# Exponents of an attention-like layer from one product with the running maxima laid along one partition

## The chip, the cores and the metric
One core of one Trainium2 chip. The metric is device time of one execution in microseconds (us), the median of the runs. PE is TensorE's matmul side, DVE is VectorE, ACT is ScalarE, POOL is GpSimd, SP is SyncE, which here only issues DMAs.

## The reference
x and the context are 8 batches of 256 tokens by 128. First layer: attention with 8 heads of 16, causal, with decay gates; second layer: a mixture of experts. The part that matters here, of each batch and head:

```
ig, fg = gate_in @ igate_w.T + igate_b, gate_in @ fgate_w.T + fgate_b    # gate_in = [q, k, v]
log_f_cum = cumsum(log_sigmoid(fg))
log_D = where(ltr, log_f_cum[s] - log_f_cum[t] + ig[t], -inf)
max_log_D = max(log_D, axis=-1)
D = exp(log_D - max_log_D)
C = (q @ k.T / sqrt(16)) * D
normalizer = max(abs(sum(C)), exp(-max_log_D))
h = (C / (normalizer + 1e-6)) @ v           # then a norm over each head, times norm_w; x = x + h
x = x + shared_experts(ln(x)) + top_4_of_16_experts(ln(x))
```

With G[t] = ig[t] - log_f_cum[t] and M[s] = the running maximum of G, the exponent is G[t] - M[s]: a row of G spread over all s, less a row of M spread over all t.

## The kernel before
**Tiling.** The 8 batches are taken in 4 pairs; a unit is one batch with 4 of its 8 heads, so a pair i has 4 units, 4i to 4i+3, and there are 16. A slot v of each engine's program works on several units at once; r is v modulo 4. Slots 0 to 15 are the attention half (about 14 to 88 us of the span), the slots after them the experts. All engines run orders that are written out by hand in loops over v, and wait on semaphores.

**Rows of a pair.** `gates(i)` on PE makes the gate projections in PSUM, `take_gates(i)` on ACT turns them into a softplus in four operations (L606 to L612), `gate_rows(i)` on DVE makes the scans: nF (L1200), Grow (L1205) and Mrow (L1208). Batch 0's 8 heads lie on partitions 0 to 7, batch 1's on 32 to 39. `high_rows(i)` on ACT rounds G and -M to the short matmul type (Gst, Mst on partitions 0 to 39), and DVE puts the remainders on partitions 64 to 103 (L1212, L1217); it also makes FM = M + F for the exponentials of rows (L1220). `token_factors(i)` and `query_factors(i)` on ACT and `turn_rows(i)` on PE bring row factors into PSUM, `read_rows(i)` and `weigh_values(b)` on DVE read them (L1241, L1243, L1256), and `make_state(b)` on PE waits for that (L937).

**Exponents of a unit, E(u).** `exponents(u)` adds two kinds of products in pE (128 x 4 heads x 2 tiles x 128): G as the stationary operand against `sel`, a matrix that picks one row for each head (L902, 4 matmuls of 256 columns), and `sel` as the stationary operand against -M (L906, 4 of 256). ACT's `decay(u)` takes the exponential (L644), POOL's `causal(u)` zeroes what is above the diagonal (L469), DVE's `weigh(u)` multiplies by the query-key products in pQK (L1265), PE's `heads(u)` multiplies with the values (L958 to L966). `products(u)` (L925) writes pQK and waits until `weigh(u-1)` has read it. pE is single too: E(u) waits for the exponential of u-1.

**PE's order in a slot:** exponents(v+1), make_state (v even), turn_queries (r = 0), turn_heads (v odd), gates(i+1) (r = 1), heads(v-1), products(v+1), turn_rows(i+1) (r = 3), then steps of the router. At a pair's start three dense products without use (HOLD, L895) stand ahead of E.
**ACT's:** decay(v+1), take_gates(i+1) (r = 1), take_heads(v-1), take_queries (r = 0), first_norm (r = 3), high_rows, query_factors, token_factors (r = 2), then square_heads, head_rstd, router steps and copies of weights.
**DVE's:** weigh(v), weigh_values, gate_rows(i+1) (r = 2), mask_state, head_variance, normalizers and scale_heads (v odd), read_rows (r = 3), centre_values (r = 1).
**POOL's:** causal(v+1), finish(b) (v odd), steps of weights and router.

Of the kernel before, what the change touches and what calls it, by code (L numbers as in the profile page):

```python
# [55 lines left out]
F_STEP, G_STEP, M_STEP, NEGC_STEP, SUM_STEP, GATE_STEPS = 1, 2, 3, 4, 5, 5  # L56
# [5 lines left out]
def build(nc, x, ctx_rows, ctx_cols, consts, up_w, down_w, out):  # L62
    with ExitStack() as stack:
# [15 lines left out]
        spares = sb("spares", [P, 8 * PTOK])  # L79
# [8 lines left out]
        sel = sb("sel", [P, ROWS, P], F32R)  # L88
# [78 lines left out]
        selflat = sel[:, :, :].rearrange("p r s -> p (r s)")  # L167
# [5 lines left out]
        yT = [spare(4 + k) for k in range(2)]  # L173
        res = [spare(6 + k) for k in range(2)]
        gact_hi = [selflat[:, k * PTOK:(k + 1) * PTOK] for k in range(3)]
        gact_lo = [selflat[:, 3 * PTOK:4 * PTOK], Gst[:, :, :].rearrange("p i s -> p (i s)"),
# [12 lines left out]
        def gelu_bank(n):  # L189
            return pQK[:, 2 * (n % 2):2 * (n % 2) + 2, :, :].rearrange("p h k s -> p (h k s)")  # L190

# [62 lines left out]
        split_ready = sem("split_ready")  # L254
        row_exps = sem("row_exps")
# [85 lines left out]
        WARM_UP, WARM_GATES, HOLD = 5, 3, 3  # L341
# [39 lines left out]
        def _(sp):  # L381
# [73 lines left out]
        def _(pool):  # L455
# [67 lines left out]
            def low_gact(n):  # L523
# [4 lines left out]

            nc.gpsimd.memset(keys[:, :, 0:PTOK], 0.0).then_inc(keys_zeroed, 1)
# [10 lines left out]
            nc.gpsimd.tensor_copy(sel[:, :, :], selrow[:, :, :].rearrange("p b h -> p (b h)").unsqueeze(2).to_broadcast(  # L540
                [P, ROWS, P])).then_inc(sel_ready, 1)
            second_pair_norm()
            causal(0)
            for v in range(SLOTS):
# [22 lines left out]
        def _(act_e):  # L567
# [46 lines left out]
            def high_rows(i):  # L614

                act_e.wait_ge(gate_steps, GATE_STEPS * i + G_STEP)
                if i == 0:
                    act_e.wait_ge(pool_consts, 1)
                if i >= 2:
                    act_e.wait_ge(E_in_psum, 4 * (i - 1))  # L620
                nc.scalar.activation(Gst[0:SPAN, i % 2, :], Grow[:, :], ACT.Copy).then_inc(split_hi, 1)
                act_e.wait_ge(gate_steps, GATE_STEPS * i + M_STEP)
                nc.scalar.activation(Mst[0:SPAN, i % 2, :], Mrow[:, :], ACT.Copy, scale=-1.0).then_inc(split_hi, 1)

            def token_factors(i):

                act_e.wait_ge(gate_steps, GATE_STEPS * i + NEGC_STEP)
# [3 lines left out]
                act_e.wait_ge(gate_steps, GATE_STEPS * i + SUM_STEP)  # L631
# [8 lines left out]
            def decay(u):  # L640
                act_e.wait_ge(E_in_psum, u + 1)
                if u >= 2:
                    act_e.wait_ge(C_ready, u - 1)
                nc.scalar.activation(D[:, u % 2, :, :, :].rearrange("p h k s -> p (h k s)"),  # L644
                                     pE[:, :, :, :].rearrange("p h k s -> p (h k s)"), ACT.Exp).then_inc(exp_done, 1)
# [124 lines left out]
            for v in range(SLOTS):  # L770
# [15 lines left out]
                if r == 1 and i + 1 < PAIRS:  # L786
                    take_gates(i + 1)
                if 1 <= v < UNITS:
                    take_heads(v - 1)
                if r == 0 and 1 <= i and i + 1 < PAIRS:  # L790
                    take_queries(i + 1)
# [46 lines left out]
        def _(pe):  # L838
# [48 lines left out]
            def exponents(u):  # L887
# [5 lines left out]
                if bb == 0 and q == 0 and i:  # L893
                    for _ in range(HOLD):
                        nc.tensor.matmul(up_bank(0), sel[:, 0, :], selflat[:, 0:PTOK], start=True, stop=True)  # L895
                if u == 0:
                    pe.wait_ge(sel_ready, 1)
                pe.wait_ge(split_G, i + 1)
# [676 lines left out]
```

## Time and profile before

| | |
|---|---|
| median of 3 runs | 160.47 us (157.88 to 162.35) |
| the profiled execution | 157.9 us, its span 156.1 us |
| PE, DVE, ACT, POOL busy | 145.3, 102.7, 106.4, 99.7 us |
| mean granted clock of PE | 0.989 of full |
| operations shown | 16 units; E of 8 matmuls each |

A busy PE is not PE at its peak, since matmuls are pipelined; times of start are from the span's start. The difference between span and execution, 1.8 us, lies outside the kernel's instructions.

### The profile page before, as it was taken

Reading aid. Unit: us, or ns where it says so; the run is one execution under the profiler, and the core shown is the slowest. Engines: PE = TensorE matmul, PEld = TensorE weight load, DVE = VectorE, ACT = ScalarE, POOL = GpSimd, SP = SyncE. Lnnn points to the kernel's source line nnn. Section 1 sums busy time; section 2 is a strip of 40 time slices with the busy share of each in tenths; the row PEclk is TensorE's granted clock in tenths of the full one; section 3 lists DMA queues with packets and bytes.
Section 4 is the critical chain, followed back from the end, with each engine's and each line's share of the span. In section 5 each row is a group of like instructions: output and inputs, shape, how many; then the busy total and the mean of one; then the engine's idle time right before and its main releaser. Section 6 shows DMA issues by size and latency. Waiting matters only on the chain.

```text
span 156.1 us, 3588 instructions
## 1 busy us (share of the span) xinstructions
PE 145.3 (93%) x1216; PEld 102.1 (65%) x1216; DVE 102.7 (66%) x323; ACT 106.4 (68%) x223; POOL 99.7 (64%) x101
## 2 busy tenths in 40 slices
PE   6999889999999999899998988999989999999981
PEld 3354667777776777678775764556657788887741
DVE  2568996958999689787974569562495337653601
ACT  3255738585677878985659593579988968868700
POOL 8747523222460828739779899458956898977900
PEclk9999999999999999997899999999999999999999
DMA  5999980000000000000003991697002892998202
GB/s 107 282 243 342 249 222 17 4 2 0 4 0 0 4 0 4 0 6 0 0 6 91 227 220 22 152 224 164 0 0 49 225 232 58 241 227 207 67 0 67
DMA packets 13234, 15.48 MB, mean 99 GB/s; under 512 B 1488, under 2 KB 7648, under 8 KB 13216
## 3 DMA queue, kind: packets, MB, share of 16 engines
q1 hardware_dynamic: 12848, 14.82, 38.3%
q10 hardware_dynamic: 368, 0.43, 1.5%
q8 instruction: 10, 0.16, 0.5%
q14 instruction: 8, 0.07, 0.2%
HBM read 14.07 MB, written 1.18 MB: 98 GB/s over the span
## 4 chain that ended last, share of the span: by engine, by line
PE 65%; DVE 11%; ACT 10%; POOL 6%; issue 6%; DVEq 0%; ACTq 0%; POOLq 0%
PE pQK L925 8%; PE pE L1097 5%; PE pE L902 5%; PE pE L906 4%; POOL hrstd L499 4%; PE pH L962 3%; PE pH L966 3%; ACT x2hat L675 3%; PE pT L1070 3%; PE pH L958 2%; PE pE L1039 2%; DVE Mrow L1208 2%; PE pT L1071 2%; PE pT L1072 2%; PE pE L1041 2%
## 5 line engine op out<-in xcount | busy, mean ns | idle before, releaser
L469 POOL TENSOR_SCALAR_AFFINE_SELECT D<-D 128x1024 f32<-128x1024 f32 x16 | 18.3, 1141 | 27.8 <-ACT D L644 27.8
L1265 DVE TENSOR_TENSOR C<-pQK,D 128x1024 f32<-128x1024 f32 x16 | 19.5, 1218 | 4.5 <-PE pQK L925 2.7
L644 ACT ACTIVATE D<-pE 128x1024 f32<-128x1024 f32 x16 | 16.3, 1018 | 6.6 <-PE pE L906 6.5
L925 PE MATMUL pQK<-qT,keys 32*128 32x128 f32 x256 | 18.6, 283 | 1.0 <-DVE C L1265 1.0
L731 ACT ACTIVATE sel<-spares 128x512 fp32r<-128x512 f32 x27 | 16.9, 627 | 3.5 <-PE pT L1072 1.2
L925 PEld LDWEIGHTS pQK<-qT,keys 32*128 32x128 f32 x256 | 15.5, 186 | 4.4 <-issue 4.4
L526 POOL TENSOR_TENSOR Mst<-spares,sel 128x512 fp32r<-128x512 f32 x9 | 11.6, 1293 | 5.2 <-ACT sel L731 5.2
L1402 DVE TENSOR_TENSOR spares<-pQK,laid 128x512 f32<-128x512 f32 x12 | 8.1, 686 | 7.7 <-ACT pQK L721 7.7
L721 ACT ACTIVATE pQK<-pE 128x512 f32<-128x512 f32 x21 | 12.3, 584 | 1.1 <-DVE spares L1402 1.1
L902 PE MATMUL pE<-sel,Gst 128*128 128x256 f32 x64 | 11.8, 308 | 0.6 <-DVE Gst L1212 0.3
L526 POOL TENSOR_TENSOR sel<-spares,sel 128x512 fp32r<-128x512 f32 x9 | 11.6, 1290 | 0.9 <-ACT sel L731 0.8
L526 POOL TENSOR_TENSOR Gst<-spares,sel 128x512 fp32r<-128x512 f32 x9 | 11.6, 1288 | 0.8 <-ACT sel L731 0.7
L1039 PE MATMUL pE<-x2hi,up_hi 128*128 128x512 f32 x24 | 11.0, 458 | 0.9 <-ACT spares L721 0.4
L906 PE MATMUL pE<-Mst,sel 128*128 128x256 f32 x64 | 11.0, 295 | 0.0
L902 PEld LDWEIGHTS pE<-sel,Gst 128*128 128x128 f32 x64 | 8.8, 193 | 3.3 <-DVE Gst L1212 1.1
L1402 DVE TENSOR_TENSOR spares<-pQK,keys 128x512 f32<-128x512 f32 x8 | 5.5, 690 | 6.3 <-ACT pQK L721 6.3
L651 ACT ACTIVATE hT<-pH 128x256 f32<-128x256 f32 x16 | 6.1, 380 | 5.1 <-PE pH L966 4.8
L1041 PE MATMUL pE<-x2hi,up_lo 128*128 128x512 f32 x24 | 9.5, 395 | 0.0
L1040 PE MATMUL pE<-x2lo,up_hi 128*128 128x512 f32 x24 | 9.5, 394 | 0.0
L906 PEld LDWEIGHTS pE<-Mst,sel 128*128 128x128 f32 x64 | 9.1, 197 | 0.4 <-DVE Mst L1217 0.2
L1097 PE MATMUL pE<-D 128*128 128x512 f32 x10 | 7.3, 901 | 1.5 <-DVE D L1417 1.5
L675 ACT ACTIVATE x2hat<-x_sb,shift,rstd 128x128 f32<-128x128 f32 x16 | 6.8, 484 | 1.7 <-DVE shift L1327 1.7
(208 smaller groups left out, 372.2 us busy)
## 6 DMA issues: line engine op xcount, KB each, us to landing
laid<-gate_rows_hbm SPq DMA_DIRECT2D x12, 256.0 KB, 6.2
keys<-gate_rows_hbm SPq DMA_DIRECT2D x8, 256.0 KB, 5.3
x_sb<-x SPq DMA_DIRECT2D x4, 256.0 KB, 5.0
ctxT<-ctx_cols SPq DMA_DIRECT2D x4, 256.0 KB, 4.9
ctx_sb<-ctx_rows SPq DMA_DIRECT2D x4, 256.0 KB, 5.6
ctxT<-gate_rows_hbm SPq DMA_DIRECT2D x4, 256.0 KB, 4.7
D<-gate_rows_hbm SPq DMA_DIRECT2D x4, 256.0 KB, 4.4
C<-gate_rows_hbm SPq DMA_DIRECT2D x4, 256.0 KB, 6.6
```

The source lines that it names most:

```text
L469: nc.gpsimd.affine_select(out=d, in_=d, pattern=[[0, UHEADS * TILES], [1, P]], compare_op=ALU.is_ge, fill=0.0, base=0, channel_multiplier= ...
L526: nc.gpsimd.tensor_tensor(gact_lo[n % 3], gact[n % 4], gact_hi[n % 3].bitcast(F32), ALU.subtract).then_inc(gact_lo_ready, 1)
L644: nc.scalar.activation(D[:, u % 2, :, :, :].rearrange("p h k s -> p (h k s)"), pE[:, :, :, :].rearrange("p h k s -> p (h k s)"), ACT.Exp). ...
L731: nc.scalar.activation(gact_hi[n % 3], gact[n % 4], ACT.Copy).then_inc(gact_hi_ready, 1)
L902: nc.tensor.matmul(pE[:, 2 * half:2 * half + 2, k, :], Gst[:, i % 2, k * P:(k + 1) * P], sel[:, r:r + 2, :], start=(k == 0), stop=False, s ...
L906: last = nc.tensor.matmul(pE[:, j, :, :], sel[:, bb * HEADS + q * UHEADS + j, :], Mst[:, i % 2, :], start=False, stop=True, skip_group_che ...
L925: last = nc.tensor.matmul(pQK[:, 2 * group + e, k, :], keys[rows, e, a + k * P:a + (k + 1) * P], qT[rows, i % 2, t:t + P], start=True, sto ...
L1039: nc.tensor.matmul(up_bank(n), up_hi[:, w], x2hi[:, t], start=True, stop=False)
L1041: nc.tensor.matmul(up_bank(n), up_lo[:, w], x2hi[:, t], start=False, stop=True).then_inc(up_in_psum, 1)
L1097: nc.tensor.matmul(up_bank(0), zeros[:, 0:P], zeros, start=True, stop=True)
L1265: nc.vector.tensor_tensor(C[:, u % 2, :, :, :].rearrange(flat), pQK[:, :, :, :].rearrange(flat), D[:, u % 2, :, :, :].rearrange(flat), ALU ...
L1402: nc.vector.tensor_tensor(gact[n % 4], gelu_bank(n), laid_gates(g, c), ALU.mult).then_inc(gact_ready, 1)
```

## The change
Pair 1 (i = 0) keeps its form. For pairs 2 to 4:

- `fan` takes the place of `sel`: [128, 2 batches, 8 heads, 2 tiles, 128], 16 KB a partition instead of 8. POOL fills it in two copies, one at the start as before and one in slot 0.
- Partitions 40 and 41 of `fan` receive the maxima of all 8 heads of both batches, high and low halves, by four DMAs a pair on SP's queue (`lay_maxima`), after the pair before has made its last exponents. Partitions 40 and 41 of Gst hold -1. So one product with Gst as the stationary operand gives G - M: a unit's exponents are two matmuls of 512 columns (`laid_exponents`), and pE is written tile by tile, head by head; ACT reads it in that order.
- The low halves and FM move from DVE to POOL (`late_splits` in slot r = 1, `late_sums` in r = 2); one `finish` in two moves from r = 1 to r = 2.
- The chain of rows moves one slot forward: PE's gates(i+1) to the end of slot r = 0 (gates(1) into slot 0, ahead of products(1)), take_gates to the end of ACT's slot r = 0, gate_rows and high_rows to r = 1; centre_values goes to r = 2, take_queries ahead of take_heads.
- HOLD becomes six products of 256 columns. Dense products within units exist in the code (`KEEP_FROM`), but from unit 16 on, so there are none.
- yT and res of the experts lie in vx instead of spares.

```
-F_STEP, G_STEP, M_STEP, NEGC_STEP, SUM_STEP, GATE_STEPS = 1, 2, 3, 4, 5, 5
+F_STEP, G_STEP, M_STEP, NEGC_STEP, SUM_STEP = 1, 2, 3, 4, 5
+LAID_FROM = 1
+GATE_BASE = [0, 5, 9, 13]
+HIGH_ROW, LOW_ROW = 40, 41
...
+            def lay_maxima(i):
+                def lay(first, to):
+                    for bb in range(2):
+                        here = slice(first + LO * bb, first + LO * bb + HEADS)
+                        sp.dma_start(fan[to:to + 1, bb, :, :, :].rearrange("p h k s -> p h (k s)").bitcast(F32),
+                                     Mst[here, i % 2, :].bitcast(F32)).then_inc(maxima_laid[i], 16)
+                sp.wait_ge(E_in_psum, 4 * i)
+                sp.wait_ge(sel_ready, 2)
+                sp.wait_ge(split_hi, 2 * i + 2)
+                lay(0, HIGH_ROW)
+                sp.wait_ge(late_split_M, i - LAID_FROM + 1)
+                lay(ROW_LO, LOW_ROW)
...
+            def late_splits(i):
+                pool.wait_ge(D_ready, 4 * i - 1)
+                pool.wait_ge(split_hi, 2 * i + 1)
+                nc.gpsimd.tensor_tensor(Gst[ROW_LO:BOTH, i % 2, :], Grow[:, :], Gst[0:SPAN, i % 2, :].bitcast(F32),
+                                        ALU.subtract).then_inc(late_split_G, 1)
+                pool.wait_ge(split_hi, 2 * i + 2)
+                nc.gpsimd.tensor_tensor(Mst[ROW_LO:BOTH, i % 2, :], Mrow[:, :], Mst[0:SPAN, i % 2, :].bitcast(F32),
+                                        ALU.subtract).then_inc(late_split_M, 1)
+            def late_sums(i):
+                pool.wait_ge(gate_steps, GATE_BASE[i] + M_STEP)
+                nc.gpsimd.tensor_tensor(FM[:, :], Mrow[:, :], nF[:, :], ALU.subtract).then_inc(late_sum, 1)
+            def fan_out(k):
+                nc.gpsimd.tensor_copy(fan[:, :, :, k, :],
+                                      selrow[:, :, :].unsqueeze(3).to_broadcast([P, 2, HEADS, P])).then_inc(sel_ready, 1)
...
-                if v % 2 == 1 and 5 <= v < UNITS:
+                if r == 1 and i + 1 < PAIRS:
+                    late_splits(i + 1)
+                    pool.wait_ge(late_split_M, i + 2 - LAID_FROM)
+                if r == 2 and i + 1 < PAIRS:
+                    if i:
+                        finish((v - 6) // 2)
+                    late_sums(i + 1)
+                elif v % 2 == 1 and 5 <= v < UNITS and not (r == 1 and i + 1 < PAIRS):
                     finish((v - 5) // 2)
+                if v == 0:
+                    fan_out(1)
...
+                if r == 1 and i + 1 < PAIRS:          # ACT
+                    high_rows(i + 1)
                 if r == 2 and i + 1 < PAIRS:
-                    high_rows(i + 1)
                     query_factors(i + 1)
                     token_factors(i + 1)
...
+                if r == 0 and i + 1 < PAIRS:
+                    take_gates(i + 1)
...
-                    for _ in range(HOLD):
-                        nc.tensor.matmul(up_bank(0), sel[:, 0, :], selflat[:, 0:PTOK], start=True, stop=True)
+                    for _ in range(2 * HOLD):
+                        dense(i - 1)
...
+            def laid_exponents(u, b, q, i, bb):
+                pe.wait_ge(late_split_G, i - LAID_FROM + 1)
+                pe.wait_ge(late_split_M, i - LAID_FROM + 1)
+                for _ in range(2 if u >= KEEP_FROM else 0):
+                    dense(i)
+                pe.wait_ge(maxima_laid[i], 16 * 4)
+                for k in range(TILES):
+                    last = nc.tensor.matmul(pE_tiles[:, k, :, :], Gst[:, i % 2, k * P:(k + 1) * P],
+                                            fan[:, bb, q * UHEADS:(q + 1) * UHEADS, k, :], start=True, stop=True)
+                last.then_inc(E_in_psum, 1)
...
-                if r == 1 and i + 1 < PAIRS:
-                    gates(i + 1)
+                if v == 0:
+                    gates(1)
                 if 1 <= v <= UNITS:
                     heads(v - 1)
                 if v + 1 < UNITS:
                     products(v + 1)
+                if r == 0 and 1 <= i and i + 1 < PAIRS:
+                    gates(i + 1)
...
+                if i > LAID_FROM:                      # gate_rows, ahead of the first scan
+                    dve.wait_ge(row_exps, i)
...
+                if i >= LAID_FROM:                     # gate_rows, after Mrow
+                    dve.wait_ge(gate_steps, base + M_STEP)
+                    nc.vector.tensor_scalar(negc[:, :], Mrow[:, P - 1:P], -1.0, None, ALU.mult).then_inc(gate_steps, 1)
+                    return
...
+            nc.vector.memset(Gst[32:64, :, :].bitcast(F32), -1.0).then_inc(minus_ones, 1)
             gate_rows(0)
...
-                if r == 2 and i + 1 < PAIRS:
+                if r == 1 and i + 1 < PAIRS:
                     gate_rows(i + 1)
...
-                if r == 1 and i + 1 < PAIRS:
+                if r == 2 and i + 1 < PAIRS:
                     centre_values(i + 1)
```

## Rows read from the trace of the kernel before

**Rows 1.** The page: busy time and share of each engine.
```profile
PE 145.3 (93%) x1216; PEld 102.1 (65%) x1216; DVE 102.7 (66%) x323; ACT 106.4 (68%) x223; POOL 99.7 (64%) x101
```
**Rows 2.** PE in order of time, 38 to 57 us: start, us, line, operation.
```profile
38.57 0.73 PE L902 MATMUL pE<-sel,Gst 128*128 128x256 f32 x4
...
40.14 0.64 PE L860 MATMUL pS<-ctxT,gwc 128*32 128x256 f32 x8
...
41.03 0.40 PE L958 MATMUL pH<-C,vx 128*32 128x128 f32 x8
...
43.17 0.75 PE L902 MATMUL pE<-sel,Gst 128*128 128x256 f32 x4
...
45.46 1.16 PE L925 MATMUL pQK<-qT,keys 32*128 32x128 f32 x16
46.55 0.97 PE L895 MATMUL pE<-sel 128*128 128x512 f32 x3
...
48.87 0.60 PE L979 MATMUL pT<-cst,hT 128*128 128x128 f32 x4
...
52.37 0.71 PE L902 MATMUL pE<-sel,Gst 128*128 128x256 f32 x4
...
53.59 0.27 PE L937 MATMUL pH<-vw,ctx_sb 128*32 128x36 f32 x8
...
56.54 0.73 PE L902 MATMUL pE<-sel,Gst 128*128 128x256 f32 x4
```
**Rows 3.** DVE, ACT and POOL in order of time, 40 to 47 us.
```profile
40.25 0.18 DVE L1284 SCALAR_TENSOR_TENSOR nrm<-pT,tokq 128x16 f32<-128x16 f32 x1
...
40.95 0.42 DVE L1299 TENSOR_TENSOR hc<-pT,rinv 128x256 f32<-128x256 f32 x1
...
41.28 0.47 ACT L606 ACTIVATE soft<-pS,gbias 40x256 f32<-40x256 f32 x1 [0.45 <-PE pS L865]
...
42.57 0.51 ACT L612 ACTIVATE soft<-soft,one 40x256 f32<-40x256 f32 x1
...
43.29 1.22 DVE L1265 TENSOR_TENSOR C<-pQK,D 128x1024 f32<-128x1024 f32 x1 [0.16 <-PE pQK L925]
...
44.43 1.02 ACT L644 ACTIVATE D<-pE 128x1024 f32<-128x1024 f32 x1 [0.21 <-PE pE L906]
...
44.50 0.68 DVE L1200 TENSOR_TENSOR_SCAN nF<-below,soft 40x256 f32<-40x256 f32 x1
...
45.21 0.48 DVE L1205 SCALAR_TENSOR_TENSOR Grow<-pS,gbias,nF 40x256 f32<-40x256 f32 x1
...
45.52 1.09 POOL L469 TENSOR_SCALAR_AFFINE_SELECT D<-D 128x1024 f32<-128x1024 f32 x1 [0.99 <-ACT D L644]
...
45.72 1.43 DVE L1208 TENSOR_TENSOR_SCAN Mrow<-Grow 40x256 f32<-40x256 f32 x1
```
**Rows 4.** PE in order of time: the dense products of the pair 4.
```profile
65.42 0.94 PE L895 MATMUL pE<-sel 128*128 128x512 f32 x3
66.19 0.63 PE L902 MATMUL pE<-sel,Gst 128*128 128x256 f32 x4
```
**Rows 5.** PE in order of time, products(1), with PE's idle time before it.
```profile
19.96 1.16 PE L925 MATMUL pQK<-qT,keys 32*128 32x128 f32 x16 [0.99 <-DVE C L1265]
```
**Rows 6.** DMA issues: count, KB each, median us from issue to landing.
```profile
keys<-ctx_cols SPq DMA_DIRECT2D x28, 32.0 KB, 3.7
...
gate_rows_hbm<-gate_rows_sb SPq DMA_DIRECT2D x4, 32.0 KB, 1.6
```
**Rows 7.** POOL's L483, of finish: ns min/median/max, first and last start.
```profile
L483 POOL TENSOR_TENSOR y<-y,cst x7: 729/741/1262, 42.7 to 93.0; 128x256 f32<-128x256 f32 x7
```
**Rows 8.** Windows of PE (us, busy, granted clock, DMA), and PE around them.
```profile
72.00:73.00 1.00, 1.00 (x7) 0.50 0.00 0
```
```profile
71.64 1.02 PE L902 MATMUL pE<-sel,Gst 128*128 128x256 f32 x4
...
76.43 0.73 PE L902 MATMUL pE<-sel,Gst 128*128 128x256 f32 x4
```

More of the change, by code:

```diff
@@ L172, in build @@
         gact = [spare(k) for k in range(4)]
[L173 to L176, printed above, removed]
+        yT = [vx[:, 0, 2 * k:2 * k + 2, :, :].rearrange("p t h v -> p (t h v)") for k in range(2)]
+        res = [vx[:, 1, 2 * k:2 * k + 2, :, :].rearrange("p t h v -> p (t h v)") for k in range(2)]
+        gact_hi = [fan_flat[:, k * PTOK:(k + 1) * PTOK] for k in range(3)]
+        gact_lo = [fan_flat[:, 3 * PTOK:4 * PTOK], Gst[:, :, :].rearrange("p i s -> p (i s)"),
                    Mst[:, :, :].rearrange("p i s -> p (i s)")]
@@ L254, in build @@
         split_ready = sem("split_ready")
+        late_split_G = sem("late_split_G")
+        late_split_M = sem("late_split_M")
+        late_sum = sem("late_sum")
+        minus_ones = sem("minus_ones")
+        maxima_laid = [sem(f"maxima_laid{i}") for i in range(PAIRS)]
         row_exps = sem("row_exps")
@@ L419, in _ @@
                 load_keys(i)
+            def lay_maxima(i):
[10 more added lines that the diff above has]
+                lay(ROW_LO, LOW_ROW)
+            for i in range(LAID_FROM, PAIRS):
+                lay_maxima(i)
             def store(g, tiles):
@@ L539, in _ @@
             pool.wait_ge(dve_consts, 3)
-            nc.gpsimd.tensor_copy(sel[:, :, :], selrow[:, :, :].rearrange("p b h -> p (b h)").unsqueeze(2).to_broadcast(
-                [P, ROWS, P])).then_inc(sel_ready, 1)
+            fan_out(0)
             second_pair_norm()
@@ L621, in high_rows @@
                 nc.scalar.activation(Gst[0:SPAN, i % 2, :], Grow[:, :], ACT.Copy).then_inc(split_hi, 1)
-                act_e.wait_ge(gate_steps, GATE_STEPS * i + M_STEP)
-                nc.scalar.activation(Mst[0:SPAN, i % 2, :], Mrow[:, :], ACT.Copy, scale=-1.0).then_inc(split_hi, 1)
+                act_e.wait_ge(gate_steps, GATE_BASE[i] + M_STEP)
+                nc.scalar.activation(Mst[0:SPAN, i % 2, :], Mrow[:, :], ACT.Copy,
+                                     scale=-1.0 if i < LAID_FROM else 1.0).then_inc(split_hi, 1)
             def token_factors(i):
-                act_e.wait_ge(gate_steps, GATE_STEPS * i + NEGC_STEP)
+                act_e.wait_ge(gate_steps, GATE_BASE[i] + NEGC_STEP)
                 if i:
@@ L643, in decay @@
                     act_e.wait_ge(C_ready, u - 1)
[L644 to L645 removed]
+                if u < 4 * LAID_FROM:
+                    nc.scalar.activation(D[:, u % 2, :, :, :].rearrange("p h k s -> p (h k s)"),
+                                         pE[:, :, :, :].rearrange("p h k s -> p (h k s)"), ACT.Exp).then_inc(exp_done, 1)
+                else:
+                    nc.scalar.activation(D[:, u % 2, :, :, :], pE_tiles.rearrange("p k h s -> p h k s"), ACT.Exp
+                                         ).then_inc(exp_done, 1)
             def take_heads(u):
@@ L900, in exponents, with dense @@
                     for half in range(2):
-                        r = bb * HEADS + q * UHEADS + 2 * half
+                        h0 = q * UHEADS + 2 * half
                         nc.tensor.matmul(pE[:, 2 * half:2 * half + 2, k, :], Gst[:, i % 2, k * P:(k + 1) * P],
-                                         sel[:, r:r + 2, :], start=(k == 0), stop=False, skip_group_check=True)
+                                         fan[:, bb, h0:h0 + 2, 0, :], start=(k == 0), stop=False, skip_group_check=True)
                 pe.wait_ge(split_ready, i + 1)
                 for j in range(UHEADS):
-                    last = nc.tensor.matmul(pE[:, j, :, :], sel[:, bb * HEADS + q * UHEADS + j, :],
+                    last = nc.tensor.matmul(pE[:, j, :, :], fan[:, bb, q * UHEADS + j, 0, :],
                                             Mst[:, i % 2, :], start=False, stop=True, skip_group_check=True)
                 last.then_inc(E_in_psum, 1)
+            def laid_exponents(u, b, q, i, bb):
[8 more added lines that the diff above has]
+                last.then_inc(E_in_psum, 1)
+            def dense(i):
+                nc.tensor.matmul(up_bank(0)[:, 0:SEQ], Gst[:, i % 2, 0:P], Mst[:, i % 2, :], start=True, stop=True)
             def products(u):
@@ L1136, in _ @@
                     products(v + 1)
+                if r == 0 and 1 <= i and i + 1 < PAIRS:
+                    gates(i + 1)
                 if r == 3 and i + 1 < PAIRS:
```

31 lines of the change are left out of this document (18 added, 13 removed).

## The prediction
> **What bounds the kernel now.** I read the page's busy shares first: PE is busy 93% of the span, the other engines about two thirds [rows 1], and the granted clock is full but in one stretch past the middle [rows 8]. So until shown otherwise a microsecond taken from PE is a microsecond of time. The change touches only the attention half (units 0 to 15, about 14 to 88 us), so I then read PE's timeline over one whole pair, the second, units 4 to 7 [rows 2]. I write T for the moment at which PE starts E(6), the exponents of unit 6 (38.57). Each unit goes through PE in the order E(v+1), heads(v-1), products(v+1), back to back: products(7) ends at 46.55 = T+7.98. Only there does PE wait, under and after the three dense products that hold the clock, and E(8) is through at 48.87 = T+10.30. Then turn_heads, heads, products(8) and turn_rows run to 52.37 = T+13.80, and E(9) follows.
> One thing is hidden behind E(9): make_state(4) starts at 53.59, 1.22 us after turn_rows ended, and that is the length of the road qdec, tokq, vw on DVE (read_rows and weigh_values), not of E(9) alone [rows 2]. The next pair's T is 56.54, so one pair takes 17.97 us.
> Last I read the other engines in the same stretch, because the change moves the whole chain from gates to maxima one unit forward [rows 3].
>
> **What the change takes from PE.** An E is eight f32r matmuls of 256 columns: from E(6)'s start at 38.57 to gates' first product at 40.14 lies one E and turn_heads (0.5); E(7) at 43.17 lasts about 1.1 to the heads [rows 2]. The new E is two matmuls of 512 columns. Three dense ones of 512 took 65.42 to 66.19, 0.26 each [rows 4], so two take 0.5 to 0.55. Gain 0.5 for each of 12 units, 6.0 in all, if PE never waits. The bounds of the new E are 0.5 and, if the strided moving operand or the wait on two stationary loads costs, 0.8.
> The twofold number of dense products at a pair's start has half the columns each: no difference. ACT's exponential reads the same 1024 elements in another order: I keep 1.02 [rows 3], with nothing for it below and at most 0.1 above.
>
> **First pair.** gates(1) goes into slot 0, ahead of products(1). There PE sat idle for 0.99 us, waiting for C(0) [rows 5], and gates takes 0.89 (40.14 to 41.03 [rows 2]), so it is free: -0.9. Against it, the new memset of Gst's rows stands on DVE ahead of the first scan, on the opening chain; from the nearest row it is worth 0.25 (between 0 and 0.5): +0.25. The second fan_out on POOL falls where POOL waits for the exponential of unit 2. E(4) is 0.5 shorter. Before, E(4) waited a few tenths for the split of G after the dense products; now it waits for the maxima's DMAs. For them I have two rows: 32 KB land 1.6 us after issue in a quiet queue, 3.7 us while the inputs are loading [rows 6]. At 26 us the inputs are in, so I take 1.6 to 2.0. The low halves can be issued only after the unit's exponents, ACT's high half and POOL's split (about 27 us), so they land near 29, about 0.4 after PE is through the dense products: the old wait for the new one. First pair: -0.9 + 0.25 - 0.5 = -1.15 (between -1.7 and +1.0, with a landing of 3.7).
> The Trainium skill, "DMA: Bandwidth & Descriptors", Anatomy of one DMA, puts the fixed part of a DMA at about 2.0 us and says that most of it is the receipt of the write; by it this wait would be 0.4 longer than by the row of 1.6. No row here shows an 8 KB transfer inside SBUF.
>
> **Second pair, where the expected gain goes.** Now gates(i+1) stands behind products of slot r=0, that is at T, and the softplus chain goes ahead of decay(6) on ACT. Step by step, with the rows' durations:
> gates start at T; soft starts 1.14 after gates' start (40.14, 41.28) and the four ACT steps end 1.80 later (41.28 to 43.08): T+2.94. Decay(6), which before began 1.24 after T, now begins here and ends at T+3.97; causal(6) on POOL runs T+4.05 to T+5.14 [rows 3]. DVE meanwhile: nF from T+3.0 (0.71 to the next), Grow (0.51), so Mrow's scan begins at T+4.22, inside POOL's causal. In the trace Mrow at 45.72 began 0.20 after causal at 45.52 and took 1.43 us, ending 0.54 after it [rows 3]. Here the scan would end at T+5.69. Both hang on the same ACT step, so they meet each time. Then negc, normalizers(3 steps) and scale_heads, 1.1 us (40.25 to 41.37), which the code has behind gate_rows: T+7.0. Only then C(6), 1.22 us [rows 3], and products(7) start 0.14 after it: T+8.3.
> PE would be there earlier. Before, products(7) began at T+6.9 (45.46); with two shorter E it would be T+5.9. So PE idles 2.4 us in slot r=2, which it did not before, and products(7) ends at T+9.4 against T+7.98. Dense products 0.77 [rows 4], E(8) 0.55: through at T+10.7 against T+10.30. That is +0.4. E(9) is shorter by 0.5 but gives nothing, since make_state(4) still waits the 1.22 us of read_rows and weigh_values after turn_rows. So the second pair is 0.4 slower, not 1.5 to 2.0 faster. What DVE gave away (two splits and the sum, three of some 0.4) is gone from that chain, but they never stood between Mrow and C once the chain is moved; POOL's splits (0.65 each, from 0.74 for 128x256 [rows 7], the partitions cost nothing) delay only the DMAs.
> Do the DMAs hide? Mst's high half is out at T+6.1, the low at T+6.8, issued by T+7.5, landed at T+9.1 to 9.5; PE asks at T+10.15. Hidden with 0.6 to spare; with 3.7 it costs 1.1. POOL's finish, now ahead of late_sums, three operations like L483's, 2.4 with the gaps [rows 7], brings row_exps at about T+13.1, turn_rows begin at T+13.4: just hidden; if a finish takes 0.5 more, that shows.
>
> Who stands behind the new waits: on PE, behind the wait for the maxima, turn_heads, heads and products(8); on POOL, behind the splits' wait for ACT, the next causal, which has slack here since decay(7) comes only at about T+8.4, after ACT's square_heads, which waits for scale_heads; on SP, behind lay_maxima, only the router's gate rows, due long after.
> **Third pair.** The same, with ACT's weights copies and DVE's second_shift in the line; the two shorter E again go into the wait. The scan may here begin ahead of causal and be shorter. I take +0.4 again, between 0 and +1.3.
> **Last pair.** E(14) is on PE's path: -0.5. E(15) is not: turn_x2(1) waits for ACT, which hangs on the turned gates, not on E(15).
>
> **The clock.** In one stretch, units 12 and 13, the clock fell to half (1.2 GHz): 0.50 between 72 and 73 us. Unit 13's slot took 71.64 to 76.43, 4.79 us [rows 8], the same work at full clock 43.17 to 46.55, 3.38 us [rows 2]: a fall costs 1.4. It came after a stretch with products, turn_rows and logits but no E. After the change E has half the columns and PE idles 2.4 us twice. I reckon with one fall more than before: +1.4.
> The Trainium skill, "TensorE: Matmul & The Clock Gate", Part 1, says that the default state is throttled and activity releases it; the row agrees in that the fall came after thinner work. By that rule a kernel with less PE work can lose more than it saved, which is the first rival below.
>
> **Sum.** -1.15 + 0.4 + 0.4 - 0.5 = -0.85; with one fall more, +0.55. The profiled execution took 157.9 us (span 156.1); it would become 158.4. The runs' median is 160.47, so I say 161.0. A measurement of this kernel tells about 2% (3.2 us) from no change.
>
> **Rivals.**
> A, the clock falls often (0.25). Place: units 4 to 15. Price 1.4 a fall; it decides from three further falls on. With four further falls: -0.85 + 5.6 = +4.75, 165.2. For it: half the dense columns gone, new idle. Against: at 18.98 to 19.96 PE idled 1 us beside thin work and the clock stayed full; a wait absorbs part of a fall.
> B, the maxima land late (0.10). 3.7 instead of 1.6 to 2.0 us: about +1.7, +1.1, +1.0, so +2.95 on 160.5 without a further fall, 163.4. For it: each transfer writes one partition, and there are four in a row on SP's queue. Against: the queue is quiet.
> C, PE gets its full gain (0.10). C(6) comes in time, because DVE interleaves otherwise than I think: -6.0 - 0.9 + 0.25, less 1.5 for E(9) and its like, about -5: 155.4. Against: the order of DVE's queue is written out in the code.
> D, nothing shows, since no E is on the path and the moved gates only shift waits (0.05): 160.5.
> The forecast, between no and two further falls, has 0.50. It spans 159.6 (no fall) to 162.5 with its own uncertainty 158.5 to 163. The range 158.0 to 165.2 leaves out C and the worst of A. Faster by over 2%: 0.10 (C). Slower by over 2%: A's 0.22, half of B, and a little of the forecast: 0.30. Same: 0.60.
>
> **What the profile after would show.** E of two matmuls, some 0.55 apart from the next work; gates(1) in the former idle of 0.99 us; in slots 6 and 10 PE idle of about 2 us ahead of products(7) and (11), ended by C, and Mrow of 1.4 us beside causal; decay(6) 1.2 us later behind its E; the pair's period about 18.4; PE's wait for the maxima at E(4) alone, some 0.4; the mean granted clock 0.97 to 0.98. The prediction is wrong if C(6) doesn't wait for gate_rows, if a DMA lands later than 2.5 us after issue, or if the clock has more than two new falls or none.

## The result and the profile after

| | before | after |
|---|---|---|
| median | 159.18 us (157.76 to 162.35, 4 runs) | 165.53 us (164.29 to 165.91, 4 runs) |
| profiled execution, span | 157.9, 156.1 us | 165.18, 163.5 us |
| mean granted clock of PE, profiled | 0.989 | 0.922 |
| time at half clock, 2 x (1 - mean clock) x span | 3.4 us | 25.5 us |

The ratio is 1.0475 (interval 1.0374 to 1.0577): 4.75% slower. Forecast was no change, with slower at 0.3; 165.53 lies just above the range's end of 165.2, which was rival A's figure. Executions of these kernels differ by how long the clock stood at half; ratios are of runs within 1.5% of a kernel's fastest, so I give the clocks beside them.

The page after: PE's busy row, then its granted clock in 40 slices of 4.1 us. PE is busy 2.3 us longer than in [rows 1] although it has 63 matmuls fewer.
```profile
PE 147.6 (90%) x1153; PEld 99.5 (61%) x1153; DVE 100.3 (61%) x315; ACT 106.2 (65%) x223; POOL 108.1 (66%) x111
...
PEclk9999999999965999958555999999999999999998
```
The windows of the same kernel (us, PE busy, granted clock, DMA share, GB/s). The stretches with a lower clock are 45 to 52, 69 to 73 and 76 to 90 us.
```profile
28.00:44.00 16.00, 14.31 (x191) 1.00 0.01 3
44.00:56.00 12.00, 9.54 (x76) 0.72 0.02 4
56.00:68.00 12.00, 10.09 (x152) 1.00 0.02 3
68.00:76.00 8.00, 7.58 (x69) 0.79 0.01 3
76.00:92.00 16.00, 15.77 (x144) 0.57 0.02 5
92.00:120.00 28.00, 26.25 (x151) 1.00 0.66 152
```
PE in order of time, the rows that answer to [rows 2, 4]. T of the second pair is now 37.92 (the gates), 0.65 ahead of before.
```profile
29.69 0.71 PE L986 MATMUL pE<-fan,Gst 128*128 128x512 f32 x2 [1.18 <-DMA fan<-Mst]
...
37.92 0.64 PE L925 MATMUL pS<-ctxT,gwc 128*32 128x256 f32 x8
...
38.92 0.74 PE L986 MATMUL pE<-fan,Gst 128*128 128x512 f32 x2
39.50 0.60 PE L1062 MATMUL pT<-cst,hT 128*128 128x128 f32 x4
...
46.10 2.08 PE L1008 MATMUL pQK<-qT,keys 32*128 32x128 f32 x16 [2.02 <-DVE C L1356]
48.11 1.65 PE L991 MATMUL pE<-Mst,Gst 128*128 128x256 f32 x6
...
59.20 0.64 PE L925 MATMUL pS<-ctxT,gwc 128*32 128x256 f32 x8
...
67.08 1.16 PE L1008 MATMUL pQK<-qT,keys 32*128 32x128 f32 x16 [1.55 <-DVE C L1356]
```
The new E is 0.58 us to the next operation (38.92 to 39.50). Products(7) wait 2.02 us for C and then take 2.01 (46.10 to 48.11) instead of 1.09: the clock is at half when they start. The pair from 37.92 to 59.20 takes 21.28 us against 17.97.

The other engines in that pair, the rows that answer to [rows 3].
```profile
40.35 0.51 ACT L667 ACTIVATE soft<-soft,one 40x256 f32<-40x256 f32 x1
40.88 1.02 ACT L708 ACTIVATE D<-pE 128x1024 f32<-128x1024 f32 x1
```
```profile
41.97 1.09 POOL L497 TENSOR_SCALAR_AFFINE_SELECT D<-D 128x1024 f32<-128x1024 f32 x1 [5.30 <-ACT D L708]
```
```profile
40.89 0.68 DVE L1287 TENSOR_TENSOR_SCAN nF<-below,soft 40x256 f32<-40x256 f32 x1 [1.41 <-ACT soft L667]
41.61 0.48 DVE L1292 SCALAR_TENSOR_TENSOR Grow<-pS,gbias,nF 40x256 f32<-40x256 f32 x1
42.12 1.48 DVE L1295 TENSOR_TENSOR_SCAN Mrow<-Grow 40x256 f32<-40x256 f32 x1
43.64 0.14 DVE L1300 TENSOR_SCALAR negc<-Mrow 40x1 f32<-40x1 f32 x1
...
44.40 0.42 DVE L1390 TENSOR_TENSOR hc<-pT,rinv 128x256 f32<-128x256 f32 x1
44.74 1.21 DVE L1356 TENSOR_TENSOR C<-pQK,D 128x1024 f32<-128x1024 f32 x1
```
This part of the chain came as predicted: softplus out at T+2.9, the scan beginning inside POOL's causal and 1.48 us long, C(6) from T+6.8.

**Where the time went.** By PE's marks, profile against profile: 0.65 us gained up to T of the second pair; lost 3.3 us from there to the third pair's T (21.28 against 17.97); then 2.2 us to E(14) and 2.5 from there to turn_x2(1), the stretches of the second fall and of the long third one. The sum is 7.4, the difference of the spans.

### The profile page after: what moved, and what is told of

Read it like the earlier page. It is cut to its first block, busy times and chain, and to the rows that moved or that the text cites. A ratio compares the mean times of both kernels' runs of the same rounds, so it can differ in the third digit from the quotient of the medians.

```text
span 163.5 us, 3499 instructions
## 1 busy us (share of the span) xinstructions
PE 147.6 (90%) x1153; PEld 99.5 (61%) x1153; DVE 100.3 (61%) x315; ACT 106.2 (65%) x223; POOL 108.1 (66%) x111
## 3 DMA queue, kind: packets, MB, share of 16 engines
HBM read 14.07 MB, written 1.18 MB: 93 GB/s over the span
## 4 chain that ended last, share of the span: by engine, by line
PE 57%; ACT 13%; DVE 12%; POOL 6%; issue 5%; DMA 4%; SPq 1%; DVEq 0%; ACTq 0%; POOLq 0%
PE pQK L1008 8%; POOL hrstd L527 4%; PE pH L1045 3%; PE pE L986 3%; PE pH L1041 3%; PE pH L1049 2%; DMA x_sb<-x 2%; ACT x2hat L739 2%; PE pT L1153 2%; ACT fan L795 2%; PE pT L1062 2%; PE pE L1122 2%; PE pT L1154 2%; PE pT L1155 2%; PE pE L1124 2%
## 5 line engine op out<-in xcount | busy, mean ns | idle before, releaser
L497 POOL TENSOR_SCALAR_AFFINE_SELECT D<-D 128x1024 f32<-128x1024 f32 x16 | 17.7, 1105 | 28.6 <-ACT D L708 25.0
L1008 PE MATMUL pQK<-qT,keys 32*128 32x128 f32 x256 | 21.3, 311 | 3.6 <-DVE C L1356 3.6
L795 ACT ACTIVATE fan<-spares 128x512 fp32r<-128x512 f32 x27 | 16.9, 626 | 3.5 <-PE pT L1155 1.2
L554 POOL TENSOR_TENSOR Mst<-spares,fan 128x512 fp32r<-128x512 f32 x9 | 11.6, 1290 | 5.2 <-ACT fan L795 5.1
L708 ACT ACTIVATE D<-pE 128x1024 f32<-128x1024 f32 x12 | 12.2, 1012 | 1.8 <-PE pE L986 1.8
L554 POOL TENSOR_TENSOR fan<-spares,fan 128x512 fp32r<-128x512 f32 x9 | 11.6, 1294 | 0.9 <-ACT fan L795 0.9
L554 POOL TENSOR_TENSOR Gst<-spares,fan 128x512 fp32r<-128x512 f32 x9 | 11.6, 1294 | 0.8 <-ACT fan L795 0.7
L986 PE MATMUL pE<-fan,Gst 128*128 128x512 f32 x24 | 10.7, 537 | 1.3 <-DMA fan<-Mst 1.2
L1045 PE MATMUL pH<-qdec,state 32*64 32x128 f32 x64 | 8.2, 339 | 0.0
L1041 PE MATMUL pH<-C,vx 128*32 128x128 f32 x128 | 7.9, 324 | 0.0
L1122 PEld LDWEIGHTS pE<-x2hi,up_hi 128*128 128x128 f32 x24 | 4.5, 188 | 4.7 <-issue 4.0
```

Of the source, the lines that this page charges most:

```text
L497: nc.gpsimd.affine_select(out=d, in_=d, pattern=[[0, UHEADS * TILES], [1, P]], compare_op=ALU.is_ge, fill=0.0, base=0, channel_multiplier= ...
L554: nc.gpsimd.tensor_tensor(gact_lo[n % 3], gact[n % 4], gact_hi[n % 3].bitcast(F32), ALU.subtract).then_inc(gact_lo_ready, 1)
L795: nc.scalar.activation(gact_hi[n % 3], gact[n % 4], ACT.Copy).then_inc(gact_hi_ready, 1)
L986: last = nc.tensor.matmul(pE_tiles[:, k, :, :], Gst[:, i % 2, k * P:(k + 1) * P], fan[:, bb, q * UHEADS:(q + 1) * UHEADS, k, :], start=Tru ...
L1008: last = nc.tensor.matmul(pQK[:, 2 * group + e, k, :], keys[rows, e, a + k * P:a + (k + 1) * P], qT[rows, i % 2, t:t + P], start=True, sto ...
L1041: nc.tensor.matmul(bank[32 * j:32 * j + 32, 0:P], vx[:, i % 2, t, q * UHEADS + j, :], C[:, u % 2, j, 0, :], start=True, stop=True, skip_gr ...
```

## The experiments

Half-clock time is worked out as in the table from each run's clock. "Against before" is the ratio with its interval, from runs shared on the same chip. The 39 runs of before that were taken beside the experiments show the price of the clock: 156.5 to 157.1 us at 0 us of half clock, 157.7 to 158.1 at 3.4, 158.8 at 6.9, 160.5 to 160.7 at 10.2, 162.1 to 162.5 at 13.5, and 166.7 in the one run with 31.3. That is 0.3 to 0.44 us for each us at half clock: 0.42 for the runs with 13.5, 0.32 for the one with 31.3.

| run | us of each run | half-clock us of each | against before |
|---|---|---|---|
| after | 165.2, 165.9, 165.9, 164.3 | 25.5, 28.6, 24.0, 20.5 | 1.0475 (1.0374 to 1.0577) |
| e1_keep | 165.5, 162.0, 162.9, 160.7 | 12.8, 6.7, 11.3, 7.3 | 1.029 (1.0198 to 1.0381) |
| e2_fill | 169.2, 172.8, 162.7, 163.8 | 31.5, 45.1, 13.5, 10.7 | 1.0378 (1.0286 to 1.0469) |
| e3_norm_first | 169.4, 167.7, 169.5, 167.6 | 39.2, 31.9, 37.6, 31.5 | 1.0714 (1.063 to 1.0798) |
| e4_order_only | 168.1, 165.9, 167.9, 168.3 | 13.6, 10.2, 13.6, 13.7 | 1.0651 (1.0562 to 1.074) |
| e5_thin_old_order | 158.8, 159.1, 161.1, 162.6 | 15.1, 15.4, 21.7, 17.1 | 1.0223 (0.9949 to 1.0498) |
| e6_gates1 | 155.9 to 156.9 (8 runs), 161.3, 165.5 | 0 to 3.4, 13.7, 31.1 | 0.9977 (0.9951 to 1.0004) |
| e7_no_dma | 167.1, 165.2, 158.9, 163.0 | 34.7, 23.9, 6.9, 20.6 | none |
| e8_keep_norm | 161.4, 161.2, 165.6, 161.5 | 3.8, 3.5, 20.6, 3.8 | 1.0307 (1.0276 to 1.0338) |
| e9_edge | 166.0, 167.2, 162.2, 161.5 | 21.4, 23.8, 18.0, 6.7 | 1.0286 (1.019 to 1.0382) |
| e10_edge_fill | 170.0, 166.0, 167.7, 164.6 | 27.2, 14.8, 21.9, 10.1 | 1.0504 (1.0401 to 1.0608) |
| e11_before_edge | 156.5 to 156.9 (6 runs) | 0 to 0.6 | 0.9957 (0.9909 to 1.0005) |
| e12_keep4 | 159.9, 161.9, 160.4, 161.7 | 0, 6.7, 3.5, 6.7 | 1.0232 (1.0154 to 1.031) |
| e13_keep4_norm | 160.1, 160.1, 160.6, 160.5 | 0.9, 1.3, 3.5, 3.5 | 1.0217 (1.0169 to 1.0264) |
| e14_keep4_old_order | 183.4, 183.9, 188.8, 188.9 | 41.0, 44.4, 54.6, 54.6 | none |

**e1_keep and e12_keep4: two, and four, dense products ahead of each new E.**
```
-        WARM_UP, WARM_GATES, HOLD, KEEP_FROM = 5, 3, 3, UNITS
+        WARM_UP, WARM_GATES, HOLD, KEEP_FROM = 5, 3, 3, 4
-                for _ in range(2 if u >= KEEP_FROM else 0):     # e12 only
+                for _ in range(4 if u >= KEEP_FROM else 0):
```


> Edit: KEEP_FROM is 4, so two dense products of 256 columns stand ahead of the exponents of each of units 4 to 15. Clock theory: in the changed kernel the granted clock falls three times (45 to 52, 69 to 73, 76 to 90 us); slots at the lower level cost 3.0, 1.5 and 6.0 us more than at full clock by the rows, and the kernel before had 1.4 of this. With denser work at least the fall of 14 us goes: mean granted clock 0.97 or more against 0.922, time 5 to 7 us under the changed kernel, that is 0.97 to 1.01 of the kernel before. Order theory (the gates' chain moved forward, a wait of 2.0 us ahead of products(7)): the 24 products only add work, 12 pairs of 0.23 us less what falls in waits: 1 to 2.5 us slower than the changed kernel, ratio 1.05 to 1.065, even if the clock comes back.

> Edit: four dense products of 256 columns ahead of the exponents of each of units 4 to 15, so that PE has as many columns as in the kernel before (1024 and 1024), with the changed kernel's order and DMAs. Clock theory: full clock throughout but after the longest wait; at full clock the thinness gains nothing any more and the waits for C remain: 1.02 to 1.035 of before, mean clock 0.985 or more. If the clock still falls as in the changed kernel, the number of columns is not what it follows.


Adding PE work that computes nothing made the kernel faster, from 165.5 to 162.4 and 161.0 us (medians of all runs). With two, half-clock time is 7 to 13 us instead of 20 to 29; with four, one run is at full clock throughout and the rest have 3.5 to 6.7, two of them with a mean clock of 0.979, where 0.985 or more was expected. The gain of the first is less than the 5 to 7 us expected, since falls remained. Windows of e12, same columns as above:
```profile
44.00:56.00 12.00, 10.51 (x136) 1.00 0.02 4
56.00:68.00 12.00, 10.79 (x146) 1.00 0.02 5
68.00:76.00 8.00, 7.77 (x96) 1.00 0.01 3
76.00:92.00 16.00, 14.36 (x182) 1.00 0.35 82
```
At full clock e12 takes 159.9 us where before takes 156.6: 3.3 us slower without any fall. Its waits are PE's 0.63 for the maxima and these for C (products in slots 6, 10, 12 and 13, the first two shown):
```profile
46.17 1.16 PE L1008 MATMUL pQK<-qT,keys 32*128 32x128 f32 x16 [1.10 <-DVE C L1356]
...
65.26 1.16 PE L1008 MATMUL pQK<-qT,keys 32*128 32x128 f32 x16 [0.80 <-DVE C L1356]
```
with 0.72 and 0.41 they add up to 3.66 us.

**e5_thin_old_order: the thin exponents alone, in the order of before.**
```
                 pe.wait_ge(split_G, i + 1)
+                if i:
+                    pe.wait_ge(split_ready, i + 1)
+                    r = bb * HEADS + q * UHEADS
+                    for k in range(TILES):
+                        last = nc.tensor.matmul(pE_tiles[:, k, :, :], Gst[:, i % 2, k * P:(k + 1) * P],
+                                                sel[:, r:r + UHEADS, :], start=True, stop=True)
+                    last.then_inc(E_in_psum, 1)
+                    return
```


> Edit: the kernel before, with its order, where units 4 to 15 make their exponents by two products of 512 columns from G alone (it leaves out the maxima in them, so values overflow; all other work stays, the splits on VectorE too). This is what thinner exponents are worth without the moved chain and without the maxima's DMAs. If a kernel with less PE work at the same waits loses the clock (thinness as the cause): new falls appear although no new wait stood ahead of them, and the time is 0.99 to 1.03 of before. If only waits of 2 us cause falls: clock as before (one fall), 4 to 5 us faster, ratio 0.97.


No moved chain, no DMAs, no wait over 1.03 us in the attention half, and yet 15 to 22 us at half clock in all four runs. In before's 39 runs this was so once, and 38 had 13.8 or less. In the profiled run the fall starts where before's did, behind the logits and without a wait in some five us ahead of it, and then goes on over units 13 to 15:
```profile
56.00:68.00 12.00, 10.64 (x147) 1.00 0.01 2
68.00:76.00 8.00, 8.00 (x71) 0.64 0.01 2
76.00:92.00 16.00, 15.79 (x160) 0.75 0.42 98
```
So thinner exponents by themselves lose the clock more often. That the values overflow here was not tested as a cause. They gain too: at 0.42 us for each us at half clock the 158.8 of the first run would be 152.5 at full clock, at 0.32 it would be 154.0, against 156.6 for before. This is worked out, no run showed it.

**e4_order_only: the moved order alone, with the old eight products.**
```
-LAID_FROM = 1
-GATE_BASE = [0, 5, 9, 13]
+LAID_FROM = 4
+GATE_BASE = [0, 5, 10, 15]
-                    late_splits(i + 1)                          # nor late_sums
-                    pool.wait_ge(late_split_M, i + 2 - LAID_FROM)
```


> Edit: all pairs keep the exponents in the old form (eight products, halves split on VectorE, no maxima by DMA, no sums on GpSimd), while the moved order of gates, gate_rows and high_rows stays. If the order with its waits makes the kernel slow: PE comes to products(7) 1 us later than in the changed kernel, but C too comes 1.3 us later, the wait stays near 2.3 us, and the time is 1.03 to 1.05 of before. If the thinner exponents take the clock: with thick exponents the clock stays at or above that of before but for the wait, the long fall at 76 us is gone, and the time is 1.00 to 1.02.


Its median of 168.0 us is above that of the whole change. The waits for C are longer, since DVE's two splits and the sum stand between Mrow and C, and a fall begins at each:
```profile
48.14 2.08 PE L1006 MATMUL pQK<-qT,keys 32*128 32x128 f32 x16 [2.45 <-DVE C L1354]
...
71.49 2.08 PE L1006 MATMUL pQK<-qT,keys 32*128 32x128 f32 x16 [2.92 <-DVE C L1354]
```
```profile
44.00:56.00 12.00, 9.55 (x97) 0.72 0.01 1
68.00:76.00 8.00, 5.08 (x40) 0.72 0.01 3
76.00:92.00 16.00, 15.74 (x192) 0.93 0.01 2
```
There is no 14 us fall here, with thick exponents. I expected 1.03 to 1.05 or less and was 0.015 too low. Taken apart like this, both halves of the change cost the clock. Long waits do, whatever E looks like: the kept traces have seven waits of PE of 1.97 us or more (two here, one in the changed kernel, one in e7, three in e14), and at each a fall begins inside the wait or within 2 us behind it. After waits of 1.0 to 1.6 us some runs fell and some didn't. Thin exponents do it without such a wait (e5). The order also costs time of its own: at 0.42 us for each us at half clock this run would still take 162.4 us.

**e3_norm_first, e8_keep_norm, e13_keep4_norm: normalizers ahead of gate_rows,** with no, two and four dense products per unit.
```
+                if v % 2 == 1 and 3 <= v < UNITS:
+                    normalizers((v - 3) // 2)
+                    scale_heads((v - 3) // 2)
                 if r == 1 and i + 1 < PAIRS:
                     gate_rows(i + 1)
```


> Edit: on VectorE normalizers and scale_heads of odd slots stand ahead of gate_rows instead of behind it; they take 1.1 us and fit into its wait of 1.4 us for the softplus. The wait of PE for C(6) and C(10) shrinks from 2.0 and 1.6 to about 1.0 and 0.5 us. Order theory: 2 us less than the changed kernel (ratio 1.03 to 1.04). Clock theory: the same 2 us, and more if the shorter idle time no longer lets the clock fall at 45 us: then 4 to 5 us less (ratio 1.015 to 1.025); the fall at 76 to 90 us, ahead of which no such wait stood, stays.

> Edit: the changed kernel with both the two dense products per unit and normalizers ahead of gate_rows. Alone the first gave 1.029 of before, with one new fall after the wait of 1.56 us for C(6) in the profiled run. If shorter idle time protects the clock once the units are denser: no fall at 48 us, 1 to 3 us less than with the dense products alone, ratio 1.01 to 1.02. If the idle time has nothing to do with it: only the 1 us of the wait, ratio 1.02 to 1.03.

> Edit: four dense products per unit, and normalizers and scale_heads ahead of gate_rows. Without the second part the profiled run was at full clock and took 159.9 us, with waits for C of 1.10, 0.80, 0.72 and 0.41 us. If the waits for C are what the moved order costs at full clock: the first two shrink by up to 1.1 and 0.8 us and the time of runs at full clock is 158.2 to 159. If they are covered by something else that is late next (the maxima's DMAs at units 8 and 12, GpSimd's sums): 159.3 or more, and a wait for a DMA of 0.4 us or more appears.


In e3 the wait for C shrank from 2.02 to 1.05 us and the kernel became slower, at 32 to 39 us of half clock. Neither theory had that; a shorter wait didn't protect the clock:
```profile
44.00:56.00 12.00, 10.55 (x79) 0.60 0.02 4
56.00:68.00 12.00, 11.90 (x102) 0.55 0.01 1
```
In e13, near full clock, the first wait shrank from 1.10 to 0.26 us and gave nothing (160.1 against 159.9): the maxima of unit 8 are late next.
```profile
45.91 1.16 PE L1008 MATMUL pQK<-qT,keys 32*128 32x128 f32 x16 [0.26 <-DVE C L1356]
...
48.94 0.74 PE L986 MATMUL pE<-fan,Gst 128*128 128x512 f32 x2 [0.49 <-DMA fan<-Mst]
```
The second wait, at slot 10, stayed (0.83). e8 gave no time beyond e1 either (1.031 against 1.029), although three of its four runs had only 3.5 to 3.8 us at half clock, where e1 had 6.7 to 12.8.

**e6_gates1 and e11_before_edge: the kernel before with gates(1) in slot 0; e11 has also three dense products of 512 columns ahead of the router's logits.**
```
+                if j == 0:                                      # e11, in logits(j)
+                    pe.wait_ge(exp_done, LOGITS[0] + 2)
+                    for _ in range(3):
+                        nc.tensor.matmul(up_bank(0), sel[:, 0, :], selflat[:, 0:PTOK], start=True, stop=True)
```


> Edit: the kernel before with gates(1) alone moved into slot 0, ahead of products(1), where PE idled 0.99 us. Prediction's term: 0.9 us less, ratio 0.993 to 0.996, products(2) begin 0.9 us earlier. If the clock's falls come at chance places of PE's work, the one fall at 71.9 us may move or go, which would add or take 1.4 us.

> Edit: the kernel before with gates(1) in slot 0 and three dense products of 512 columns between turn_rows(3) and logits. The runs of before had mean clocks of 1.00, 0.989, 0.968 and 0.958 with 156.6, 157.7, 160.6 and 162.3 us. If the same thin stretch is behind its slower runs, all runs are at 0.995 or more and within 0.5 us of 156.5 to 157 (the products cost up to 0.7): ratio 0.98 to 0.997 against all runs of before. If not, the spread stays.


Moving gates(1) is worth some 0.4 us at full clock (155.9, 156.2 and 156.3 against 156.5 to 157.1), less than the 0.9 of the prediction. It didn't hold the clock: two of ten runs had 13.7 and 31.1 us at half. The second of these was profiled, and its fall lasts from 71 to 102 us:
```profile
PEclk9999999999999999965555555999999999999999
```
It is the longest fall of all, in a kernel with eight products for each E. So thin exponents make long falls frequent, but a long fall doesn't need them. With the dense products all six runs lie within 156.5 to 156.9 and have at most 0.6 us. Its windows of the stretch in which before fell [rows 8]:
```profile
68.00:76.00 8.00, 8.00 (x96) 1.00 0.01 2
```
Against before's runs at full clock it is no faster, so it counts as the steadier kernel, not as a faster one; of before's eleven runs beside it, three took 162.4 to 162.5. Six runs are few: seven of e6's ten had under 1 us at half clock too, so what the dense products add to the moved gates is likely, not shown.

**e9_edge, e2_fill, e10_edge_fill: dense products in the changed kernel at single places:** six ahead of the logits; twelve ahead of the exponents of units 7 and 11, inside the waits for C; both.
```
-                for _ in range(2 if u >= KEEP_FROM else 0):
+                for _ in range(12 if u in (7, 11) else 0):      # e2, e10
```


> Edit: the changed kernel with six dense products of 256 columns (0.7 us) between turn_rows(3) and the router's logits, the place after which the clock fell in the kernel before (71.9 us), in the changed one (76.5, for 14 us) and with thin exponents in the old order (70, for 14 us). If that thin stretch starts the long fall and the thin exponents keep it going: the long fall goes, half-clock time drops from some 24 to 10 us, time 4 to 5 us under the changed kernel, ratio 1.01 to 1.02. If units 13 to 15 lose the clock by their own thinness wherever it starts: it falls a little later, ratio stays 1.04.

> Edit: 12 dense products of 256 columns (1.4 us at full clock) ahead of the exponents of units 7 and 11 alone, where PE would else wait 2.0 and 1.6 us for C a little later; PE's path is not made longer at full clock. If the falls at 45 and 69 us come from the idle time, they go and the time is 3 to 4.5 us under the changed kernel, with the fall at 76 to 90 left (ratio about 1.02). If the thinner exponents as such cause them, the falls stay and the time is that of the changed kernel within 1 us (ratio 1.04 to 1.055).

> Edit: the same, and 12 dense products ahead of the exponents of units 7 and 11, inside the waits for C. Clock theory in full: every place of a fall is covered, half-clock time under 4 us, and the time is what the changed kernel would be at full clock, 0.985 to 1.00 of before. Order theory: waits of 2.0 and 1.6 us stay whatever fills them, ratio 1.02 to 1.03.


The better runs of e9 and e2 are 2 to 4 us under the changed kernel, with 7 to 18 us at half clock. The worse are not: e9's go to 24 and e2's to 45 us, so single places didn't cure it. In its own place each filling did what was expected in the profiled run. In e2 the falls at 45 and 69 us are gone, but the one behind them takes 27 us; in e9 the fall at 76 us is gone. The windows 44:56 and 76:92 of e2, then 76:92 of e9:
```profile
44.00:56.00 12.00, 10.48 (x123) 1.00 0.02 4
76.00:92.00 16.00, 16.00 (x138) 0.50 0.06 11
```
```profile
76.00:92.00 16.00, 14.21 (x187) 0.99 0.06 18
```
e10 should have been at full clock by my theory and has 10 to 27 us. That expectation failed. The traces show one reason: the place of a fall differs from run to run of the same program. Up to the logits e9 is the changed kernel, and yet it fell between 30 and 34 and between 37 and 47 us, where the changed kernel's profiled run was at full clock:
```profile
28.00:44.00 16.00, 14.30 (x121) 0.68 0.02 4
```
e10 too fell from 29 us on, ahead of its first filled place. So a single profiled run doesn't say where the next one falls; the comparison of half-clock time over all runs is the stronger evidence.

**e7_no_dma: without the maxima's DMAs and the wait for them;** it leaves the maxima out of the exponents.
```
-            for i in range(LAID_FROM, PAIRS):
-                lay_maxima(i)
-                pe.wait_ge(maxima_laid[i], 16 * 4)
```


> Edit: the changed kernel without the maxima's DMAs and without the wait for them (it leaves out the maxima in the exponents of units 4 to 15). In the changed kernel PE waited 1.18 us for them at unit 4 and never after. DMA theory of the slowdown: 3 us or more come back. Clock and order theory: at most 1.2 us directly; the falls after the waits for C stay, ratio 1.035 to 1.05.


Inconclusive as a time: 158.9 to 167.1 us at 6.9 to 34.7 us of half clock. Three runs of 163 us and more without these DMAs say that the DMAs are not the main thing that slows the change.

**e14_keep4_old_order: four dense products, new exponents, and the chain in its old place.**
```
-                if r == 1 and i + 1 < PAIRS:     # likewise high_rows; gates and take_gates back to r = 1
+                if r == 2 and i + 1 < PAIRS:
                     gate_rows(i + 1)
```


> Edit: four dense products per unit, the changed kernel's exponents with the maxima by DMA, but the chain of pairs 3 and 4 in the order of before (gates and softplus in r = 1, gate_rows, high rows, splits and sums in r = 2). No wait for C of more than 0.3 us in slots 6 and 10; instead the maxima are late at units 8 and 12: scan's end, ACT 0.5, GpSimd 0.7, two DMA issues 1.3, landing 1.9, less the dense products 0.7 after products(7): 3 us each. Order theory (the moved order costs more than it hides): 159 us or less. If moving the chain was worth its waits: 162 us or more.


183 us. PE waits for the split and then for the DMA, and not even four dense products per unit hold the clock after it:
```profile
29.71 0.71 PE L990 MATMUL pE<-Mst,Gst 128*128 128x256 f32 x4 [1.03 <-POOL Mst L564]
33.08 1.22 PE L985 MATMUL pE<-fan,Gst 128*128 128x512 f32 x2 [2.65 <-DMA fan<-Mst]
```
```profile
28.00:44.00 16.00, 12.32 (x84) 0.64 0.01 4
44.00:56.00 12.00, 12.00 (x120) 0.63 0.01 1
```
The edit moved gate_rows, high_rows and the splits of pair 2 back as well, not of pairs 3 and 4 alone as the expectation has it, so the wait is open at all three pairs (2.65, 2.43 and 1.97 us for the DMA beside 0.9 to 1.0 for the split). Moving the chain was needed for the DMAs; it was the smaller evil.

## Why the prediction was wrong, point by point

- **E at 0.5 to 0.55 us.** 0.58 measured, within the bounds of 0.5 to 0.8.
- **First pair, -1.15.** 0.65 gained. The wait for the maxima was 1.18 and not 0.4 us: SP needed 0.64 for each of the four issues, where I had 0.35 (the second pair's two in 0.7), and landing took 1.92, within the 1.6 to 2.0 said. SP's issues, and the last of the first pair's four transfers:
```profile
L436 SPq DMA_DIRECT2D fan<-Mst x12: 634/635/799, 25.4 to 67.2; - x12
```
```profile
27.64 1.92 DMA fan<-Mst
```
The Trainium skill ("DMA: Bandwidth & Descriptors", Anatomy of one DMA) gives a DMA a fixed part of about 2.0 us, measured on the path of GpSimd's DMAs. The 1.92 us here, on SP's queue, lie near it.
- **Second pair, the new wait for C.** Right in place and cause: 2.4 us said, 2.02 found, the scan at 1.48 for 1.43. E(9)'s gain went into the read of the rows as said: make_state waited 0.68 us for vw. The pair took 21.28 us and not 18.4, as the fall lies in it.
- **The failed step: "I reckon with one fall more than before: +1.4".** That term was mis-sized. Measured were 20 to 29 us at half clock against 3.4, which at 0.32 to 0.42 us for each is 5.5 to 11 us. The count was nearly right: the profiled run has three falls where before's had one. Their length was wrong. A fall was priced by the one of 3.4 us in before; these last 7, 3.4 and 14 us. In the long ones the products(u) take 2.01 us, not 1.09, which the short fall of before never showed, as its products ran after the clock was back. And I looked for falls only beside the new idle time, while the longest one of the changed kernel, and that of e5, have no wait in some five us ahead of them. The signs of being wrong that I had named were blind to this: C(6) waited for gate_rows, the DMAs landed within 2.5 us, and there were two new falls, not more.
- **Rival A** named the clock as what could undo the gain. That its 165.2 lies so near the 165.5 is luck in part: it stands for four further falls of 1.4 us, and there were two, longer ones; and it starts from a median of 160.5, where before took 159.2 beside the changed kernel. The range ended on its central figure instead of covering it.
- **Third and last pair.** The wait for C was 1.55 us, where about 2 was said. The stretches took +2.2 and +2.5 instead of +0.4 and -0.5, and both hold falls.
- **Without the clock.** At full clock the sum of -0.85 would have been 155.7 on 156.6. Taking 0.42 us for each half-clock us off the changed kernel's runs gives 153.9 to 155.8, but taking 0.32 gives 156.7 to 158.2, on the other side of before. So whether the changed kernel would gain at full clock is open. No run of it was at full clock, and those that were (e12) paid for it with as many columns as were saved.

What stays open: why e3 loses the clock more than the changed kernel, why e10 falls no less, and what decides in one and the same program between 0 and 31 us at half clock. What activity holds the clock was not measured here. The Trainium skill ("TensorE: Matmul & The Clock Gate", Part 1) has activity as what releases the throttle. The half-clock time goes that way with none, two and four dense products per unit: 20 to 29, 7 to 13 and 0 to 7 us (after, e1, e12). e3 doesn't fit so simply: the same work with a shorter wait had 32 to 39 us.

## What to carry to other kernels
Where some runs of a kernel are already below full clock, as 21 of before's 39 were, price a saving of matmul columns at both clock levels, and price a fall by the longest one in any run, not by the one in the profile. Read the thinnest stretch of the trace first. Compare the mean granted clock of every run before comparing times. A chain that is moved one slot forward pays where it meets an engine's fixed order (here C behind the scans), and a shorter wait there pays only if nothing is late next.

## What the runs showed that I had not expected
- The kernel before takes 156.5 to 166.7 us, with 0 to 31.3 us at half clock; most runs are near 156.6, 157.8 and 162.4 us, at 0, 3.4 and 13.5. With gates(1) moved and three dense products at one place (e11) all six runs were at the first.
- Work without use made the kernel faster by 4.5 us (165.5 to 161.0, e12).
- One issue of an 8 KB transfer from eight partitions into one takes SP 0.64 us, against 0.31 for the 32 KB of the gate rows.
